# Row-maxima products of four heads in one phase, and a new order of the six streams, in a four-layer graph-attention kernel

**Trace summary.** The page is one execution under the profiler, slowest core; times in us unless marked ns, Lnnn a source line. Parts: engine busy times, 40 slices in busy tenths (PEclk is TensorE's granted clock), DMA queues, the critical chain, the costliest instruction groups (busy, mean ns, idle before and its releaser), DMA issues.

```text
span 3153.6 us, 47634 instructions
## 1 busy us (share of the span) xinstructions
PE 2690.0 (85%) x17574; PEld 2017.7 (64%) x17668; DVE 2045.1 (65%) x5503; ACT 1227.8 (39%) x2273; POOL 804.2 (26%) x640
## 2 busy tenths in 40 slices
PE   0679989898898989889898988989899898989876
PEld 0447676766666676666667666666766666676664
DVE  3547585775858577584857758485675847567473
ACT  0224334353433435344343534435254343524341
POOL 0112231322313132231313222131322223132231
PEclk9889999999999999999999999999999998999997
DMA  3000000000000000000000000000000000000000
GB/s 122 7 14 1 15 7 1 21 1 14 8 11 11 1 21 1 14 8 8 14 1 20 2 14 8 8 14 1 14 8 14 8 8 14 1 7 8 1 8 7
DMA packets 29763, 36.74 MB, mean 12 GB/s; under 512 B 2272, under 2 KB 23648, under 8 KB 29536
## 3 DMA queue, kind: packets, MB, share of 16 engines
q1 hardware_dynamic: 29536, 33.69, 3.4%
HBM read 25.30 MB, written 8.39 MB: 11 GB/s over the span
## 4 chain that ended last, share of the span: by engine, by line
PE 54%; DVE 24%; ACT 8%; issue 8%; POOL 4%; SPq 1%; DMA 1%; DVEq 0%; another core or an unknown queue 0%; POOLq 0%; ACTq 0%
PE bank L587 12%; PE bank L546 10%; PE bank L784 7%; PE bank L561 4%; PE bank L673 4%; PE bank L679 3%; DVE bank L1077 3%; POOL exp_b L472 3%; PE bank L540 3%; DVE picked L1044 2%; PE bank L656 2%; PE bank L713 2%; DVE exp_b L1065 2%; PE bank L663 2%; PE bank L793 2%
## 5 line engine op out<-in xcount | busy, mean ns | idle before, releaser
L472 POOL TENSOR_TENSOR exp_b<-exp_b,edge_t 128x512 int32<-128x512 int32 x320 | 437.6, 1377 | 1274.7 <-DVE exp_b L1065 1274.7
L587 PE MATMUL bank<-vals_b,exp_b 128*128 128x257 f32 x2560 | 637.1, 393 | 70.3 <-POOL exp_b L472 64.6
L587 PEld LDWEIGHTS bank<-vals_b,exp_b 128*128 128x128 f32 x2560 | 472.4, 192 | 209.7 <-POOL exp_b L472 110.7
L923 ACT ACTIVATE h_sb<-bank,rden_g_b 128x256 f32<-128x256 f32 x320 | 152.2, 475 | 664.4 <-DVE rden_g_b L1221 664.4
L1065 DVE TENSOR_TENSOR exp_b<-exp_b,low_b 128x512 f32<-128x512 f32 x320 | 261.4, 832 | 143.1 <-ACT low_b L839 142.9
L1077 DVE CUSTOM_DVE_ANT_0 bank<-bank,edge_bias 128x512 f32<-128x512 f32 x512 | 338.7, 720 | 18.4 <-PE bank L605 18.4
L871 ACT ACTIVATE exp_a<-bank 128x512 f32<-128x512 f32 x512 | 265.9, 620 | 139.1 <-remote 95.4
L818 ACT ACTIVATE vals_b<-bank 128x512 f32<-128x512 f32 (+1 forms) x192 | 103.6, 546 | 474.8 <-PE bank L784 260.5
L1044 DVE CUSTOM_DVE_ANT_0 picked<-bank,edge_bias 128x512 bf16<-128x512 f32 x384 | 242.2, 687 | 71.2 <-PE bank L561 71.2
L784 PE MATMUL bank<-wo_sb,ht_all 128*128 128x259 f32 x1024 | 233.2, 382 | 13.3 <-ACT ht_all L818 13.3
L460 POOL TENSOR_TENSOR rstd_a<-var_eps_a,neg_half 128x4 f32<-128x4 f32 x48 | 50.9, 1060 | 711.5 <-DVE var_eps_a L1021 711.5
(11 more groups left out here) (185 smaller groups left out, 5459.7 us busy)
## 6 DMA issues: line engine op xcount, KB each, us to landing
x_t<-in_x_t SPq DMA_DIRECT2D x16, 512.0 KB, 3.6
xa<-in_x SPq DMA_DIRECT2D x16, 512.0 KB, 3.8
out<-h_sb SPq DMA_DIRECT2D x16, 512.0 KB, 2.9
exp_b<-in_adj SPq DMA_DIRECT2D x1, 1024.0 KB, 7.4
edge_t<-in_adj_t SPq DMA_DIRECT2D x1, 1024.0 KB, 9.5
wo_sb<-in_L_gnn_W_out SPq DMA_DIRECT2D x1, 1024.0 KB, 12.0
ht_all<-in_L_gnn_a_heads SPq DMA_DIRECT2D x4, 256.0 KB, 9.0
exp_a<-in_L_gnn_W_heads SPq DMA_DIRECT2D x2, 512.0 KB, 4.3
```

The costliest lines, as they stand in the source:

```text
L472: pool.tensor_tensor(high_exp(idx, j).bitcast(I32), high_exp(idx, j).bitcast(I32), edge_t[:, j, :], ALU.mult)\
L587: last = pe.matmul(bank(key)[:, i * width:(i + 1) * width], high_exp(idx, c)[:, t * P:(t + 1) * P], vals[:, c, 0:width], start=c == 0, sto ...
L923: act.activation(h_sb[:, t, :], bank(key)[:, 1:F + 1], ACT.Exp, scale=row["b"]["rden_g"][:, t:t + 1])\
```

**Starting point.**

| | us |
|---|---|
| median of 3 runs (3148.51 to 3150.68) | 3149.41 |
| the profiled execution | 3155.41 |
| its span, first to last instruction | 3153.6 |
| PE busy in the span | 2690.0 (85%) |
| DVE busy | 2045.1 (65%) |
| ACT busy | 1227.8 (39%) |
| POOL busy | 804.2 (26%) |

**Task.**

```python
x = _layernorm(x + _L0(x, adj))   # graph attention, 1 head, F1 = 128
x = _layernorm(x + _L1(x, adj))   # multi-head attention, 8 heads of 32, masked by adj
x = _layernorm(x + _L2(x, adj))   # graph convolution
x = _layernorm(x + _L3(x, adj))   # graph attention: 4 heads of 256, then 1, FFN, inner layer norm

# inside _L1
scores = einsum('bhqd,bhkd->bhqk', q, k) / sqrt(32)
scores = where(adj == 0, -inf, scores)
attn = softmax(scores)            # subtracts the maximum of each row
```

**Patch.**

```diff
-AT_ONCE = {"mx": 2, "st": 4}
+AT_ONCE = {"mx": 4, "st": 4}
-TURNS = ("b2 t m3 t b m b m t b2 m t b3 m4 b4 m b a2 m b m b a m b a m b2 s b a2 b m b s m a s2 a2 s m s2 a s b2 a b a s b m b3 "
+TURNS = ("b2 t m3 t b2 m b m b t m b t b m2 b6 m a3 b m a m b2 s b2 a b a m b s b a m a s a2 m s b s b2 a2 m b3 m3 b2 a m a m s "
...
```

More of the change, by code:

```diff
@@ L18 @@
 START_MAX = -3e38
-AT_ONCE = {"mx": 2, "st": 4}
+AT_ONCE = {"mx": 4, "st": 4}
 STREAMS = {"p": "pre", "m": "mid", "s": "second", "b": "back", "a": "att", "t": "tail"}
-TURNS = ("b2 t m3 t b m b m t b2 m t b3 m4 b4 m b a2 m b m b a m b a m b2 s b a2 b m b s m a s2 a2 s m s2 a s b2 a b a s b m b3 "
-         "m b m2 a2 m2 s b m a b m a b m a2 b2 m2 a2 m2 a m a m a m a2 m4 a2 m a b p2 m2 b2 m b2 m b p m a4 m2 p a m a p a2 p a "
-         "p a p")
+TURNS = ("b2 t m3 t b2 m b m b t m b t b m2 b6 m a3 b m a m b2 s b2 a b a m b s b a m a s a2 m s b s b2 a2 m b3 m3 b2 a m a m s "
+         "m b2 a b m a b m a m b m a2 m a3 m a m a m a p m2 a m2 a m a m b p m2 b2 m b2 m b p m a4 m p a m a p m a2 p2 a p a")
 AHEAD = {"pre": 2, "mid": 1, "second": 1, "back": 0, "att": 0, "tail": -1}
```

**After the run.** Change in run time: -1.1%.

The changed kernel takes 3116.2 us (median; 3115.9 to 3117.2), the kernel before beside it 3150.05. The ratio is 0.989, 95% interval 0.987 to 0.991: 34 us faster, where 78 were forecast from the trace. The direction was right, the size was not: less than half of the gain came.

What follows compares the result with a forecast made beforehand. PE was taken to lead (busy 85%), with waits for DVE. Five terms summed to 5.2 us an iteration, 78 for 15; from the profiled 3155.4 that gave 3077, and 3071 as median. Range 3035 to 3110, chance 0.58.

Steps and rivals of the forecast that it cites:

- a: Start of the iteration: a DVE addition no longer stands ahead of the last weights of `a0`; gain 0.3 us, 0 to 0.6.
- b: Hole before `x1`: `wh 0 1` fills it and the mask of `g3 0` comes 1.9 earlier; gain 1.8 us, 0.3 to 2.6.
- c: Stretch of the maxima: four heads at once free PE, but DVE sets the time and banks cost; +0.5 us, -3 to +3.
- d: Scores and sums, set by PE: waits before `a3 3 0` (1.19) and `val 0` (0.83) go; gain 2.0 us, 0 to 2.0.
- e: Last attention: `x2` fills PE's wait of 1.30 before `g3 4`; gain 0.6 us, -0.5 to 0.9.
- second rival: Maxima: PE waits 2.0 for banks at each of four places, 8.0 an iteration; slower, 3199 or up to 3274; chance 0.15.
- first rival: Order gains 1.3 us an iteration, the rest eaten by waits in maxima, scores and last attention; 3130, band 3110 to 3143; chance 0.16.
- three signs: Start to `fb 0`: L1025 wait at most 1.5, `fb 0` within 1 of `q 0`'s end, less 1.2 GHz time before `v`.
- rounds of four: Maxima on PE: 16 pairs at 0.2 become 8 rounds at 0.27; with switches and bank waits about 3.5 us of PE's time saved.
- walk through DVE's queue: Stretch of the maxima, both queues walked phase by phase: DVE ends it 1.5 us sooner than the earlier parts alone make it.
- a sign against itself: Maxima: no DVE gap over 1 was to show between the first quad and `ab 2 3`; gaps behind the quads would refute it.

Runs made afterwards that it cites:

- w2: Changed kernel plus 18 extra overwritten matmuls an iteration, 8 ahead of `x1` and two times 5 in `a0`: 3097.4 us, ratio 0.984.
- c1: Kernel before the change plus extra overwritten matmuls, 10 ahead of `x1` and 5 + 5 in `a0`: 3144.2 us, ratio 0.998.
- c3: Changed kernel with `x2` ahead of `val 3` instead of behind it: 3144.0 us, ratio 0.998.
- e1: Kernel before, old order, with the maxima taken four heads at a time, each quad at the place of its first pair: 3191.3 us, ratio 1.0125.
- w1: Changed kernel plus 9 extra overwritten matmuls an iteration, 6 ahead of `mx 1 2` and 3 ahead of `mx 1 3`: 3097.1 us, ratio 0.984.
- d4: Changed kernel plus 8 extra overwritten matmuls an iteration ahead of `x1` alone: 3101.4 us, ratio 0.984.
- d3: Changed kernel plus 9 extra overwritten matmuls an iteration ahead of `st 1 1`, where PE never waits: 3145.3 us, ratio 0.998.

**Why the size was wrong, term by term.**

The mean times by phase, before less after, give each term's measured value for an iteration:

| term | forecast | measured | by the runs |
|---|---|---|---|
| a, to the end of `a0` | +0.3 | +0.4 | +0.8 in an iteration without a spell there (20.1 against 20.9), and a spell takes back 1.6 |
| b, to `fb 0` | +1.8 | +1.1 | the wait became slower matmuls |
| c, to `fb 3` | +0.5 | -0.7 | quads drawn out, DVE beside POOL, a spell at the first scores |
| d, to `val 0` | +2.0 | +2.8 | as said, and more |
| e, to the next iteration | +0.6 | -1.1 | a spell in the last sums; the wait moved to `fb 4` |
| sum | 5.2 | 2.5 | |

Two things failed, of about the same size. To part them, take the iteration with the fewest spells of each order. In w2 one iteration has a single spell, 23 us into it; in c1, the old order, the one at the same place has such a spell 24 us into it and one in `a3 4`. Windows (same columns), c1 first:

```profile
581.97:766.56 184.59, 170.27 (x1127) 124.31 (x1125) 125.79 (x340) 76.36 (x142) 50.05 (x39) 0.98 0.03 10
```

```profile
581.75:760.88 179.13, 165.22 (x1117) 122.36 (x1123) 127.89 (x339) 76.04 (x142) 51.81 (x39) 0.99 0.03 10
```

Less the 1.7 of the spell in `a3 4`, c1's takes 182.9. By phase the new order is then ahead by 0.7 in a, 1.8 in b, -1.1 in c, 2.8 in d and -0.4 in e, 3.8 in all. It is one iteration of each, and both kernels have extra matmuls, so this is an estimate.

The first failure is a step that the working left out: it turned each wait that goes into time gained, at an unchanged clock. It knew the low clock of the first stretch as a possible gain in b and, in the second rival, as a loss in the stretch of the maxima, but gave the end and the start of the iteration no price for it. There the changed kernel pays 1.4 an iteration on the mean (182.4 against 181.0) and the kernel before 0.3. All spells together are 1.3 of the 2.7 that are missing (3.8 against 2.5).

The second is the other 1.4, which are missing even in those iterations: c was -1.1 and not +0.5, and e -0.4 and not +0.6; a and d made up 1.2 of that by coming in above their forecast. That part was luck. The measured time lies in the first rival's band, and its c of -0.8 came near; but d, which it had lost to new waits, came in full.

**a** and **b.** Of the three signs for them one came: `fb 0` starts right at the end of `q 0`, its wait is gone. The wait for L1025 is 1.88, not below 1.5. The timeline of PE, against the earlier trace rows:

```profile
1520.44 2.21 PE L539 MATMUL bank<-ident,xa 128*128 128x128 f32 x8 [1.88 <-DVE xa L1025]
...
1524.15 0.76 PE L545 MATMUL bank<-xt_hi,wq_hi 128*128 128x512 f32 x1 [0.76 <-DVE xt_lo L1007]
...
1528.52 0.56 PE L560 MATMUL bank<-ident_r,top_f 128*128 128x128 f32 x4
```

Before, `q 0` took 2.97 (1540.21 to 1543.18) and PE then waited 1.74. Now the same 12 matmuls take 4.37 without a wait, since the clock is at 0.50 up to 1527.4. PE is "less idle" by 1.74 and gains 0.34 from it. That is how idle time can go without being gained. The third sign, "less time at 1.2 GHz before `v`", failed. In a clean iteration a and b together bring 1.8 (39.1 to 37.3) of the 2.1 forecast.

**c** has two steps. On PE, 3.5 were to be saved by rounds of four. Added up over an iteration, from the first matmul of each phase or run of phases of `mx` to the next other matmul, the maxima take 8.5 before and 7.5 after, so 1.0 came. A quad that finds its banks free takes 0.43 to 0.54, hardly more than the 0.43 of a lone pair; but three of the eight are drawn out to 1.3 to 2.0 by banks that DVE still holds.

On DVE the maxima cost what they did, 21.1 in an iteration against the 21.2 of the earlier trace rows:

```profile
L1076 DVE CUSTOM_DVE_ANT_0 bank<-bank,edge_bias 128x512 f32<-128x512 f32 x32 | 21.1, 723 | 0.8 <-PE bank L604 0.8
```

That agrees with the rule of the Trainium skill that the prediction quoted (Trainium Kernel Development and Optimization, Best Practices: tiling speeds up TensorE, not the evacuation). The walk through DVE's queue was to save 1.5. The timeline of DVE, against the earlier trace rows:

```profile
1558.58 2.32 DVE L1064 TENSOR_TENSOR exp_b<-exp_b,low_b 128x512 f32<-128x512 f32 x2
...
1570.04 0.29 DVE L1212 TENSOR_SCALAR h_sb<-h_sb 128x256 f32<-128x256 f32 x1 [1.43 <-ACT h_sb L922]
...
1582.97 3.19 DVE L1064 TENSOR_TENSOR exp_b<-exp_b,low_b 128x512 f32<-128x512 f32 x2 [0.21 <-ACT low_b L838]
```

A pair of operations of `ab` lasts 2.32 or 3.19 instead of the 1.35 of the earlier trace rows, each time while POOL cuts beside it:

```profile
1556.82 2.93 POOL L471 TENSOR_TENSOR exp_b<-exp_b,edge_t 128x512 int32<-128x512 int32 x2 [15.44 <-DVE exp_b L1064]
...
1582.24 6.29 POOL L471 TENSOR_TENSOR exp_b<-exp_b,edge_t 128x512 int32<-128x512 int32 x4 [18.98 <-DVE exp_b L1064]
```

The prediction wrote that `ab 0 1` to `ab 0 3` now stand beside POOL's cuts and gave that no price. Of those one lasts 1.52; the pairs above belong to `ab 1` and `ab 2`. On the mean of 13 iterations the 12 operations of `ab` between `fb 0` and `fb 3` take 12.0 where they took 9.4, while the 10 of L1212 take 2.9 where they took 4.1: 1.5 more in all. How much of it reaches the end of the stretch is not shown; behind the pair of 3.19 DVE idles 6.7. And DVE waits 1.43 for ACT, a gap over 1 that the prediction named as a sign against itself. The waits for banks stayed below what the second rival needs. PE around the last two quads:

```profile
1574.86 0.54 PE L604 MATMUL bank<-qk 32*128 32x512 f32 x3
1576.33 0.49 PE L604 MATMUL bank<-qk 32*128 32x512 f32 x1 [0.93 <-DVE h_sb L1215]
...
1578.67 1.97 PE L539 MATMUL bank<-ident,h_sb 128*128 128x128 f32 x8
1580.57 1.78 PE L672 MATMUL bank<-exp_a,vals_a 128*32 128x512 f32 x8
```

The waits for L1076 and L1215 add up to some 2.3 in this iteration (with the 1.5 by which one quad is drawn out, 3.8), far from the 8 at which the second rival would decide. The clock did fall behind the last quad, however, as it feared: L672 takes 1.78 there, and 1.07 elsewhere. The stretch from the last quad to `st 0 2` is 0.7 longer by it than in w2, which has no spell there but in the first iteration (6.5 against 5.8 by phase).

**d** was right in both waits. `a3 3 0` and `val 0` start without one, against the earlier trace rows:

```profile
1618.84 5.47 PE L586 MATMUL bank<-vals_b,exp_b 128*128 128x257 f32 x24
...
1631.07 3.77 PE L783 MATMUL bank<-wo_sb,ht_all 128*128 128x259 f32 x16
```

The 0.8 more that came lies outside these two waits and stays open.

**e** had its sign, no wait before `g3 4`, but 1.08 appeared before `fb 4`, where there was none: the chain of `g3 4`, mask and `fb 4` lost its cover in one link instead of the other. That is no effect of the clock: in iterations without a spell at the boundary `val 0` to the next iteration takes 41.1, and before 40.8. c3 shows that `x2`'s place was worth three times what was said, against its alternative in this order.

What stays open: what makes the chip grant 1.2 GHz where it does. The runs show where spells fell and what each cost. They don't show why spells at `a0` or `a3 4` are rare before and frequent after. That c fell short is measured; that it did so by DVE beside POOL, by the drawn-out quads or by ACT's order is argued from rows, and no run takes one of them away.

**What to carry to other kernels.**

When a wait of TensorE goes, read the granted clock on both sides of it and price each spell at 1.2 GHz, in the stretches where TensorE leads, before you count the wait as gained; compare busy time too, and not idle time alone. A sum of low-clock time says nothing by itself: what counts is where the spells lie. Where an engine like DVE sets the pace, more heads in a phase can cost time by the banks that they tie up (e1), and a swap of two neighbours in the merged order can be worth more than the rewrite around it.

**What the runs showed of the hardware.**

- A spell at 0.50 costs 1.7 us in dense sums (7.59 against 5.90) and next to nothing in the stretch of the maxima: in w1, iterations with one at 50 us reach `fb 1` at 55.7 and `fb 2` at 85.6, and the two without it at 54.1 and 85.6.
- Throwaway matmuls can pay: 8 of 128x512, 1.7 us of work in a hole of TensorE, made the kernel 15 us faster (d4). In a dense stretch nine of them cost 29 us (d3).
- Iterations with the same code take different lengths in one execution, mostly 181.0 or 182.5 to 182.7 us in the changed kernel, by whether a spell falls in them. One iteration's window is therefore not enough for a difference of 1%.
- A pair of the same DVE operation (L1064) takes from 1.29 to 3.19 us, the long ones beside POOL.
